# Causal mask moved from TensorE to VectorE, and the attention loop rotated by one step

**Profiler page.** The page is one execution under the profiler, slowest core; times in us unless marked ns, Lnnn a source line. Parts: engine busy times, 40 slices in busy tenths (PEclk is TensorE's granted clock), DMA queues, the critical chain, the costliest instruction groups (busy, mean ns, idle before and its releaser), DMA issues. The chain is left out here.

```text
span 2041.7 us, 39187 instructions
## 1 busy us (share of the span) xinstructions
PE 1727.6 (85%) x11178; PEld 1421.0 (70%) x11179; DVE 1325.4 (65%) x2911; ACT 1030.0 (50%) x2290; POOL 836.5 (41%) x909
## 2 busy tenths in 40 slices
PE   6789989989988729885399999999999999648883
PEld 3456656656655628774388899999899988648772
DVE  4588888888888563333567776776677677563334
ACT  4877686787674425552244333433344333235551
POOL 0577877877877237774100100010010000057772
PEclk8779789789785859998699999999999999659997
DMA  2344434434434131113000000000000000101115
GB/s 79 99 121 132 133 115 138 129 114 149 125 120 155 52 140 49 49 49 93 15 1 0 0 0 0 0 0 0 0 0 0 0 0 0 42 16 50 48 47 138
DMA packets 88913, 122.45 MB, mean 60 GB/s; under 512 B 12186, under 2 KB 45406, under 8 KB 88320
## 3 DMA queue, kind: packets, MB, share of 16 engines
q1 hardware_dynamic: 78752, 102.14, 16.5%
q0 software_dynamic: 9216, 17.85, 3.3%
q10 hardware_dynamic: 864, 1.51, 0.2%
HBM read 106.24 MB, written 16.25 MB: 60 GB/s over the span
## 5 line engine op out<-in xcount | busy, mean ns | idle before, releaser
L2093 ACT ACTIVATE attn_probs<-attn_ps_s,attn_neg_max 128x128 f32<-128x128 f32 (+7 forms) x258 | 190.6, 739 | 369.4 <-DVE attn_neg_max L2131 283.6
L535 POOL TENSOR_TENSOR taps_in<-mac_state,mac_c_all 128x512 f32<-128x512 f32 x256 | 325.7, 1275 | 80.7 <-DVE mac_state L999 64.6
L2016 PE MATMUL attn_ps_o<-attn_v,attn_pT 128*128 x2304 | 303.5, 277 | 2.2 <-issue 1.2
L2016 PEld LDWEIGHTS attn_ps_o<-attn_v,attn_pT 128*128 128x128 f32 x2304 | 277.6, 192 | 7.8 <-issue 5.7
L1990 PE MATMUL attn_ps_s<-attn_xk,attn_y 128*128 (+1 forms) x1158 | 268.0, 359 | 1.1 <-ACT attn_probs L2093 1.1
L2131 DVE TENSOR_REDUCE attn_neg_max<-attn_ps_s 128x1 f32<-128x128 f32 (+7 forms) x258 | 194.2, 753 | 75.1 <-PE attn_ps_s L1992 73.0
L1940 POOL CAST attn_m<-attn_m_all 128x256 fp32r (+1 forms) x33 | 13.2, 400 | 547.8 <-PE attn_ps_p L1960 545.5
L1761 ACT ACTIVATE experts_hT<-experts_ps_h,experts_b 128x128 f32<-128x128 f32 x576 | 164.2, 368 | 103.9 <-PE experts_ps_h L1728 103.9
L1990 PEld LDWEIGHTS attn_ps_s<-attn_xk,attn_y 128*128 128x128 f32 x1158 | 195.6, 191 | 26.3 <-issue 1.3
L2168 DVE COPY attn_pT<-attn_ps_t 128x512 f32<-128x512 f32 (+3 forms) x384 | 198.5, 545 | 2.6
L1224 PE MATMUL mac_bank<-ident,taps_in 128*128 128x128 f32 x1024 | 191.3, 326 | 8.5 <-POOL taps_in L535 8.3
(11 more groups left out here) (266 smaller groups left out, 3067.1 us busy)
## 6 DMA issues: line engine op xcount, KB each, us to landing
mac_c_all<-c_rows SPq DMA_DIRECT2D x256, 256.0 KB, 3.3
mac_b_all<-c_rows SPq DMA_DIRECT2D x40, 256.0 KB, 3.7
combine_rows<-expert_rows SPq DMA_DIRECT2D x32, 256.0 KB, 5.1
w<-in_w SPq DMA_DIRECT2D x2, 2048.0 KB, 10.2
experts_xs<-token_rows,source POOLq DMA_INDIRECT x144, 2.5
expert_rows<-experts_ys,target POOLq DMA_INDIRECT x144, 2.3
x<-in_hidden SPq DMA_DIRECT2D x8, 256.0 KB, 5.8
token_rows<-mac_stage SPq DMA_DIRECT2D x8, 256.0 KB, 3.9
```

The costliest lines, as they stand in the source:

```text
L535: pool.tensor_tensor(read[:, i % READS, :], state[:, i % STATES, :], c_all[:, i % CSLOTS, :], ALU.mult)\
L2016: last = pe.matmul(ps_o[:, 0:D], pT[:, s % 2, j * P:(j + 1) * P], v[:, G % 2, j, (s // TB) * D:(s // TB + 1) * D], start=(j == 0), stop=(j ...
L2093: act.activation(probs[:, s % 2, 0:n], ps_s[:, s % 2, 0:n], ACT.Exp, bias=neg_max[:, s % 2:s % 2 + 1], accum_out=row_sum[:, s % 4:s % 4 + ...
```

**Old kernel.**

| what | value |
|---|---|
| time, median of 3 runs | 2043.18 us (2040.76 to 2043.46) |
| the profiled execution | 2043.49 us, span 2041.7 us |
| busy over the whole span | TensorE 85%, VectorE 65%, ScalarE 50%, GpSimd 41% |
| maximum of the scores (L2131, VectorE) | 194.2 us, 258 instructions |
| exponentials (L2093, ScalarE) | 190.6 us, 258 instructions |
| scores (L1990, TensorE) | 268.0 us, 1158 instructions |
| attention loop, from the first to the last maximum | 1022.5 to 1739.9 us of the span |

**Task.**

```python
qkv = jnp.einsum('bnc,fc->bnf', xn, w_qkv)
q, k, v = ...                                  # q * scale_attn
sim = jnp.einsum('bihd,bjhd->bhij', q, k)
causal_mask = jnp.triu(jnp.ones((n, n), dtype=bool), k=1)
sim = jnp.where(causal_mask, neg, sim)
attn = jax.nn.softmax(sim, axis=-1)
out = jnp.einsum('bhij,bjhd->bihd', attn, v)
return jnp.einsum('bnf,cf->bnc', out, w_out)   # out with the heads side by side
```

**Patch.** The identity and bf16 mask of the attention go; a float32 mask is added to the diagonal block in PSUM by VectorE, ahead of the maximum, which waits for that addition. The loop's body now holds steps 1 to 16, where step 16 is step 0 of the next round, and step 0 of the first round stands ahead of the loop; so the scores of step 2 and the turning of step 0 are ahead of the last values of the round. The scores of query tile 4 (640 keys) are written 128 columns further on, so that they lie in columns 128 to 768 of their buffer and are made of 384 and 256 columns, where they were made of 512 and 256.

```diff
@@ -1873,8 +1873,7 @@
         neg_max = s_.sb("neg_max", [P, 2])
         row_sum = s_.sb("row_sum", [P, 4])
         inv_sum = s_.sb("inv_sum", [P, 2])
-        ident16 = s_.sb("ident16", [P, P], BF16)
-        causal = s_.sb("causal", [P, P], BF16)
+        causal = s_.sb("causal", [P, P])
         ps_s = s_.ps("ps_s", [P, 2, L])
         ps_t = s_.ps("ps_t", [P, 2, CH])
         ps_p = s_.ps("ps_p", [P, CH])
@@ -1894,6 +1893,7 @@
         v_ready = s_.sem("v_ready")
         v_copied = s_.sem("v_copied")
         scores_ready = s_.sem("scores_ready")
+        masked = s_.sem("masked")
         max_ready = s_.sem("max_ready")
         probs_ready = s_.sem("probs_ready")
         turned = s_.sem("turned")
@@ -1903,18 +1903,17 @@
         added = s_.sem("added")
         block = s_.block()
 
+        def offset(i):
+            return P if i == CH // P else 0
+
         def sequence(G):
 
             return 0 if isinstance(G, int) else (G // PAIRS) % B
 
         @block.gpsimd
         def _(pool):
-            pool.memset(ident16[:, :], 0.0).then_inc(mask_steps, 1)
             pool.memset(causal[:, :], 0.0).then_inc(mask_steps, 1)
-            pool.wait_ge(mask_steps, 2)
-            pool.affine_select(out=ident16[:, :], in_=ident16[:, :], compare_op=ALU.not_equal, fill=1.0,
-                               base=0, pattern=[[-1, P]], channel_multiplier=1).then_inc(mask_steps, 1)
-
+            pool.wait_ge(mask_steps, 1)
             pool.affine_select(out=causal[:, :], in_=causal[:, :], compare_op=ALU.is_ge, fill=-1e30,
                                base=0, pattern=[[-1, P]], channel_multiplier=1).then_inc(mask_steps, 1)
 
@@ -1982,15 +1981,16 @@
                 pe.wait_ge(probs_ready, t + 1)
                 b = sequence(G)
                 n = (i + 1) * P
-                for lo in range(0, n, CH):
-
-                    hi = min(lo + CH, n)
-                    wide = max(hi, lo + 2 * P)
+                o = offset(i)
+                for lo in range(0, o + n, CH):
+
+                    hi = min(lo + CH, o + n)
+                    first = max(lo, o)
+                    wide = max(hi, first + 2 * P)
                     for k, (one, two) in enumerate(PASSES):
-                        pe.matmul(ps_s[:, i % 2, lo:wide], y[:, slot, one, i * P:(i + 1) * P],
-                                  xk[:, b % 2, two, lo:wide], start=(k == 0), stop=(hi < n and k == 2))
-                pe.matmul(ps_s[:, i % 2, i * P:n], ident16[:, :], causal[:, :], start=False, stop=True)\
-                    .then_inc(scores_ready, 1)
+                        last = pe.matmul(ps_s[:, i % 2, first:wide], y[:, slot, one, i * P:(i + 1) * P],
+                                         xk[:, b % 2, two, first - o:wide - o], start=(k == 0), stop=(k == 2))
+                last.then_inc(scores_ready, 1)
 
             def turn(G, s):
 
@@ -2034,7 +2034,6 @@
 
             pe.wait_ge(fold_lo, 2)
             pe.wait_ge(x_staged, 1)
-            pe.wait_ge(mask_steps, 4)
             for c in range(2):
                 if c > 0:
 
@@ -2046,16 +2045,16 @@
 
                     pe.wait_ge(v_copied, c)
                 project_v(0, c)
-            for s in range(2):
+            for s in range(3):
                 scores(0, s, 0, 0)
+            turn(0, 0)
             with pe.Fori(0, B * PAIRS) as G:
-                for s in range(STEPS):
+                for s in range(1, STEPS + 1):
 
                     r = s + 2
                     scores(G + r // STEPS, r % STEPS, 2 * G + r // TB, (r // TB) % 2)
-                    turn(G, s)
-                    if s > 0:
-                        values(G, s - 1)
+                    turn(G + s // STEPS, s % STEPS)
+                    values(G, s - 1)
                     if s in projections:
                         kind, ahead, c = projections[s]
 
@@ -2068,7 +2067,6 @@
                             project_y(G + ahead // 2, c, 2 * G + ahead, ahead % 2)
                         else:
                             project_v(G + 1, c)
-                values(G, STEPS - 1)
 
         @block.scalar
         def _(act):
@@ -2090,7 +2088,8 @@
 
                 act.wait_ge(max_ready, t + 1)
                 n = (i + 1) * P
-                act.activation(probs[:, s % 2, 0:n], ps_s[:, s % 2, 0:n], ACT.Exp, bias=neg_max[:, s % 2:s % 2 + 1],
+                o = offset(i)
+                act.activation(probs[:, s % 2, 0:n], ps_s[:, s % 2, o:o + n], ACT.Exp, bias=neg_max[:, s % 2:s % 2 + 1],
                                accum_out=row_sum[:, s % 4:s % 4 + 1]).then_inc(probs_ready, 1)
 
 
@@ -2105,10 +2104,12 @@
                 take_v(0, c)
             for s in range(2):
                 exponentials(0, s)
+            act.wait_ge(turned, upto[0])
+            exponentials(0, 2)
             with act.Fori(0, B * PAIRS) as G:
-                for s in range(STEPS):
-
-                    act.wait_ge(turned, UNITS * G + upto[s])
+                for s in range(1, STEPS + 1):
+
+                    act.wait_ge(turned, UNITS * (G + s // STEPS) + upto[s % STEPS])
                     exponentials(G + (s + 2) // STEPS, (s + 2) % STEPS)
                     if s in projections:
                         kind, ahead, c = projections[s]
@@ -2127,8 +2128,13 @@
 
             def maxima(G, s):
 
-                dve.wait_ge(scores_ready, G * STEPS + s + 1)
-                dve.tensor_reduce(neg_max[:, s % 2:s % 2 + 1], ps_s[:, s % 2, 0:(s % TB + 1) * P], AX.X, ALU.max,
+                t = G * STEPS + s
+                o = offset(s % TB)
+                diagonal = ps_s[:, s % 2, o + (s % TB) * P:o + (s % TB + 1) * P]
+                dve.wait_ge(scores_ready, t + 1)
+                dve.tensor_tensor(diagonal, diagonal, causal[:, :], ALU.add).then_inc(masked, 1)
+                dve.wait_ge(masked, t + 1)
+                dve.tensor_reduce(neg_max[:, s % 2:s % 2 + 1], ps_s[:, s % 2, offset(s % TB):offset(s % TB) + (s % TB + 1) * P], AX.X, ALU.max,
                                   negate=True).then_inc(max_ready, 1)
 
             def add(G, s):
@@ -2150,29 +2156,32 @@
                                          op0=ALU.mult, op1=ALU.subtract).then_inc(fold_lo, 1)
             for c in range(2):
                 rest_of_y(c, 0, 0)
-            for s in range(2):
+            dve.wait_ge(mask_steps, 2)
+            def take_turned(G, s):
+                t = G * STEPS + s
+
+                dve.wait_ge(probs_ready, t + 3)
+                dve.wait_ge(added, t + 1)
+                dve.reciprocal(inv_sum[:, s % 2:s % 2 + 1], row_sum[:, s % 4:s % 4 + 1]).then_inc(inv_ready, 1)
+                for n, (lo, hi) in enumerate(parts[s]):
+                    u = upto[s] - len(parts[s]) + n
+
+                    dve.wait_ge(turned, UNITS * G + u + 1)
+                    dve.wait_ge(pv_ready, t + 1)
+                    dve.tensor_copy(pT[:, s % 2, lo * P:hi * P], ps_t[:, u % 2, 0:(hi - lo) * P])\
+                        .then_inc(pT_copied, 1)
+
+            for s in range(3):
                 maxima(0, s)
+            take_turned(0, 0)
             with dve.Fori(0, B * PAIRS) as G:
-                for s in range(STEPS):
-                    t = G * STEPS + s
+                for s in range(1, STEPS + 1):
                     maxima(G + (s + 2) // STEPS, (s + 2) % STEPS)
-
-                    dve.wait_ge(probs_ready, t + 3)
-                    dve.wait_ge(added, t + 1)
-                    dve.reciprocal(inv_sum[:, s % 2:s % 2 + 1], row_sum[:, s % 4:s % 4 + 1]).then_inc(inv_ready, 1)
-                    for n, (lo, hi) in enumerate(parts[s]):
-                        u = upto[s] - len(parts[s]) + n
-
-                        dve.wait_ge(turned, UNITS * G + u + 1)
-                        dve.wait_ge(pv_ready, t + 1)
-                        dve.tensor_copy(pT[:, s % 2, lo * P:hi * P], ps_t[:, u % 2, 0:(hi - lo) * P])\
-                            .then_inc(pT_copied, 1)
-                    if s > 0:
-                        add(G, s - 1)
+                    take_turned(G + s // STEPS, s % STEPS)
+                    add(G, s - 1)
                     if s in projections and projections[s][0] == "y":
                         _, ahead, c = projections[s]
                         rest_of_y(c, 2 * G + ahead, ahead % 2)
-                add(G, STEPS - 1)
 
 
 class Shared:
```

**Outcome.** Run time stayed within half a per cent, down by 0.22%.

The changed kernel takes 2037.50 us (median of 20 runs, 2034.78 to 2039.80) against 2042.01 us before (20 runs on the same chip, 2038.26 to 2044.38). The ratio is 0.9978, 95% interval 0.9971 to 0.9985: 4.5 us faster, a gain of 0.22%.

The account below looks back on a forecast made before the run. TensorE was taken to bound the attention loop still, with VectorE pacing the small tiles. Savings of 18, 5.4 and 3 us, together 26, less 19 us given back in waits, net 7 us: 2036 us, range 2024 to 2048.

Parts of the forecast that it names:

- the 0.2% that the prediction drew as its line: Whole kernel: chances 0.58 for faster by over 0.2%, 0.24 for within it, 0.18 for slower.
- TensorE is the limit: Attention loop: TensorE busy 44.83 of 45 us, VectorE 31.66; TensorE savings count in full unless VectorE becomes late.
- 18 us saved by 256 mask matmuls: Attention scores: each mask matmul removed frees TensorE for 0.07 us; 256 of them are 18 us.
- 5.4 us saved by the narrower scores of tile 4: Fifth score tile: 384 fewer columns over three passes save 0.17 us, 32 times, 5.4 us.
- 3 us saved on the idle 0.36 us of TensorE: Ahead of a round's first values: 16 matmuls now in front remove half the gap, 16 x 0.18 = 3 us.
- 19 us given back by a wait, twice a round: Steps 3 and 11: values wait about 0.6 us for VectorE's addition to x, delayed by two masks; 32 times, 19 us.
- The way to end slower: Each mask worth 0.5 us, step 11's wait 1 us, later tiles waiting: 34 us back, 2051 us; chance of slower 0.18.

**Why the prediction was right.**

The prediction was 2036 us (range 2024 to 2048), faster by 7 us; the kernel went from 2042.01 to 2037.50 us, faster by 4.5. That is a gain of 0.22%, with an interval from 0.15 to 0.29%, so whether it is over the 0.2% that the prediction drew as its line isn't settled. The main cause of the gain is the rotated loop: with it alone the kernel takes 2035.35 us against 2042.97 on the same chip (ratio 0.9966), and a round of the attention loop, one of 16, 44.39 us instead of 44.89. With the mask on VectorE in both kernels the rotation still takes a round from 45.06 to 44.61 us. The mask on VectorE gives some of the gain back: added to the rotated loop it brings a round from 44.39 to 44.61, 3.6 us in 16. The narrower scores of tile 4 then add nothing.

Point by point:

- TensorE is the limit, so what is taken from it counts in full: right for the kernel before. It was busy for 44.83 of 45 us before, and the narrower scores alone took 0.29 us from a round of the kernel before.
- 18 us saved by 256 mask matmuls at 0.07 us: right in size as work taken from TensorE. The turning starts 0.06 to 0.08 us sooner after each set of scores. It isn't what moving the mask is worth: with that alone a round is 0.17 us longer.
- 5.4 us saved by the narrower scores of tile 4: near (4.7 us by the rounds of the kernel that had them alone). In the changed kernel they are worth nothing: with tile 4 wide again it takes 2037.36 us. The prediction counted them as saved and counted TensorE's early arrival in the wait, which comes to the same.
- 3 us saved on the idle 0.36 us of TensorE ahead of the first values of a round: mis-sized, and for a wrong reason. The prediction took the gap for too few matmuls queued after the loop's end and counted half. Alone the rotation is worth 8.0 us. The gap was a wait for VectorE's copy of step 0: with the mask alone moved to VectorE that copy came 0.40 us later and the values behind it 0.45 us later. After the rotation 16 matmuls of values, 1.7 us, lie in front of it, and it is gone.
- 19 us given back by a wait, twice a round: at steps 3 and 11 the values must wait for VectorE's addition to x, which two masks delay. The place, the cause and the chain (mask, maximum and exponential, both copies of y, the next mask and maximum, the copy of the turned blocks, the addition) are right, and the size is short. The prediction had 0.6 us at each; it is 0.66 us in the second half of a round and 0.95 in the first, 25.8 us in all. It had counted the slack up to the start of the values, of which 0.15 us is the time from the end of VectorE's addition to the first matmul. And in the first half TensorE arrives some 0.3 us sooner still, since the gap that vanished lies inside the same stretch, so part of what the rotation gives is waited away again.
- The sum with the measured terms: 17.4 us for the masks (256 x 0.068), 4.7 and 8.0 us, less 25.8 us, is 4.3 us, which is the 0.27 us by which each of 16 rounds is shorter. Two errors, 5 us too little for the loop and 7 us too little for the wait, cancelled in part. That 7 came near 4.5 us is in part luck.
- The way to end slower, a mask that costs 0.5 us instead of 0.3 and makes later tiles wait too, didn't come: the maximum starts 0.33 us after the mask, and all 32 waits of the values are at steps 3 and 11.

That a mask costs by where it stands and not by VectorE's load was tested: when the changed kernel leaves out the mask of query tile 3 alone, the first link of the chain, a round falls by 0.41 us; when it leaves out that of tile 6, the same number of instructions, by 0.01.

Two things stay open. A second bank of PSUM for the result of the values, which would free them from the addition to x, was not tried. Nor was the rotated loop with the narrower tile 4 and the mask left to TensorE; by the two single gains (0.50 and 0.29 us a round) it is estimated at 44.1 us a round, better than the changed kernel.

**What to carry to other kernels.**

Moving work from the engine that is the limit to one with room didn't pay here, as the receiver was in a chain that comes back to the first. To foresee that, find the stretches with little slack by the distance from the end of the releaser to the start of the waiter, and take the wake-up, here 0.15 us, off it. Inside a stretch that the chain set, the other engine's saving was worth nothing, so the parts of a change are not a sum. A change of several parts should be timed part by part: here one of three carried the gain, and alone did better than all of them by the rounds (44.39 us against 44.62), though the intervals of the two times overlap.

**What the runs showed of the hardware.**

A short idle time that the profile puts down to "issue" can be a wait on another engine. The one of 0.36 us at the start of each round moved with VectorE's copy of one step, at 0.38 and 0.43 us behind its end; behind the addition to x, which the values' last wait is for, it was 0.15 us. The trace's records of TensorE's queue show where the difference lies. The values wait for three things in turn, the copy, `v` and the addition, and the operations that carry these waits stand in the kernel before at 1252.65, 1252.75 and 1252.85, the first 0.04 us behind the copy's end; the weight load follows at 1252.99. When the copy has long ended, as with the loop rotated, the last of them stands at 1201.43, ahead of the turning, and the values at 1201.76 follow without a gap. So here what is released first is best waited for last; that wasn't tried.

The mask's bf16 matmul of 128 columns held TensorE for 0.07 us at full clock, and the float32r passes of 512 columns for 0.26 us each (three in 0.78). The Trainium skill ("TensorE: Matmul & The Clock Gate", "Wait — 56ns, not 53.3ns?") has 55.6 and 215.7 ns from start to start for back-to-back matmuls of 128 and 512 columns at that clock; in these traces both are longer, and the measured ones decide.

VectorE's maximum, behind a wait for the mask ahead of it, starts 0.33 us after that mask of 0.30 us; a reciprocal that doesn't wait for the maximum starts before it has ended (1203.06 behind a maximum of 1202.59 and 0.56 us in the changed kernel). So an instruction put ahead of one that waits for it costs here its whole length and 0.03 us.
